# Slots without a lag, gate and up in four parts, one body per weight buffer

## What was changed

- Every slot does all of its gate and up, the transposes for the next slot, then its own down.
- Gate and up are computed in four parts of two feature blocks instead of two halves of four. Two parts share a PSUM bank's two halves; even parts use one pair of banks and odd parts the other. ScalarE's silu and high part, and VectorE's product and low part, go by these parts, with part q's product ahead of part q-1's low part.
- TensorE's code has one looped body for each weight buffer, besides the body of slot 0; the separate body of an expert's first slot and the code behind the loop over fours are gone.
- ScalarE and VectorE load the numbers of a slot's weight pieces at the slot's start. ScalarE splits its pieces ahead of the gated result, where it had done so behind the previous slot's.
- The second buffer of turned rows (`x_first`) and the second down bank (`ps_y_last`) go.

```diff
--- before.py
+++ after.py
@@ -43,6 +43,8 @@
 HALVES = 2
 PPH = NPC // HALVES
 PER_SLOT = 2
+NQ = 4
+QF = FC // NQ
 NBUF = 4
 EPS = 1e-5
 W_SCALE = 2.0 ** 8
@@ -112,12 +114,11 @@
         area_h = sb("area_h", [P, NT * D], F32)
         x_sb = area_h[:, :].rearrange("p (t d) -> p t d", t=NT)
         HW = HF * P
-        silu_g = area_h[:, 0:2 * HW].rearrange("p (h n) -> p h n", h=2)
-        hidden = area_h[:, 2 * HW:4 * HW].rearrange("p (h n) -> p h n", h=2)
+        silu_g = area_h[:, 0:2 * HW].rearrange("p (q n) -> p q n", q=NQ)
+        hidden = area_h[:, 2 * HW:4 * HW].rearrange("p (q n) -> p q n", q=NQ)
         h_hi = area_h[:, 4 * HW:5 * HW].bitcast(F16).rearrange("p (c n) -> p c n", c=FC)
         h_lo = area_h[:, 5 * HW:6 * HW].bitcast(F16).rearrange("p (c n) -> p c n", c=FC)
         x_t = area_h[:, 6 * HW:6 * HW + 2 * P].bitcast(F16).rearrange("p (c n) -> p c n", c=4)
-        x_first = area_h[:, 6 * HW + 2 * P:6 * HW + 4 * P].bitcast(F16).rearrange("p (c n) -> p c n", c=4)
         staged = sb("staged", [P, EW], F32)
         w_hi = sb("w_hi", [P, NBUF * EW], F16)
         w_lo = sb("w_lo", [P, NBUF * EW], F16)
@@ -236,9 +237,9 @@
         ps_token = bank[6][:, 0:NS]
         ps_gates = bank[7][:, 0:2 * NS].rearrange("p (v s) -> p v s", v=2)
 
-        ps_gate, ps_up = [bank[0], bank[2]], [bank[1], bank[3]]
+        ps_gate, ps_up = ([bank[b + 2 * (q & 1)][:, (q >> 1) * QF * P:((q >> 1) + 1) * QF * P] for q in range(NQ)]
+                          for b in range(2))
         ps_y = bank[4][:, 0:D]
-        ps_y_last = bank[6][:, 0:D]
         ps_xt = bank[5][:, 0:2 * P].bitcast(F16).rearrange("p (c n) -> p c n", c=4)
 
 
@@ -294,7 +295,7 @@
 
         xt_done, xt_ready = sem("xt_done"), sem("xt_ready")
         gate_done, up_done, silu_done, hidden_done = sem("gate_done"), sem("up_done"), sem("silu_done"), sem("hidden_done")
-        h_hi_done, h_lo_done, down_half = sem("h_hi_done"), sem("h_lo_done"), sem("down_half")
+        h_hi_done, h_lo_done = sem("h_hi_done"), sem("h_lo_done")
         y_done, y_ready, ring_free = sem("y_done"), sem("y_ready"), sem("ring_free")
         idx_copied, end_copied, next_copied = sem("idx_copied"), sem("end_copied"), sem("next_copied")
...
@@ -785,49 +786,52 @@
 
             act.wait_ge(c_stored, 16 * NG)
 
-            def hidden_parts(s, h, first=False, last=False):
-                act.wait_ge(gate_done, s * 2 + h + 1)
-                act.activation(silu_g[:, h, :], ps_gate[h][:, :], ACT.Silu, scale=1.0 / W_SCALE).then_inc(silu_done, 1)
-                if last and h == 1:
-                    gated(s - 1, y_end[0])
-                act.wait_ge(hidden_done, s * 2 + h + 1)
-                if not first:
-                    act.wait_ge(down_half if h == 0 else y_done, s)
-                act.activation(h_hi[:, h * HF:(h + 1) * HF, :], hidden[:, h, :].rearrange("p (c n) -> p c n", c=HF),
-                               ACT.Copy).then_inc(h_hi_done, 1)
-
-            def gated(s, place=None, rows=ps_y):
-
-                act.wait_ge(y_done, s + 1)
+            def hidden_parts(s, first=False):
+
+                for q in range(NQ + 1):
+                    if q < NQ:
+                        act.wait_ge(gate_done, s * NQ + q + 1)
+                        act.activation(silu_g[:, q, :], ps_gate[q], ACT.Silu, scale=1.0 / W_SCALE).then_inc(silu_done, 1)
+                    if q == 1 and not first:
+                        act.wait_ge(y_done, s)
+                    if q >= 1:
+                        act.wait_ge(hidden_done, s * NQ + q)
+                        act.activation(h_hi[:, (q - 1) * QF:q * QF, :],
+                                       hidden[:, q - 1, :].rearrange("p (c n) -> p c n", c=QF), ACT.Copy).then_inc(h_hi_done, 1)
+
+            def gated(s, place=None):
+
                 if place is None:
                     act.wait_ge(ring_free, s + 1)
                     place = y_ring[:, ds(s & (RING - 1), 1), :].rearrange("p a d -> p (a d)")
-                act.activation(place, rows, ACT.Copy,
-                               scale=slot_gate[:, ds(s, 1)]).then_inc(y_ready, 1)
-
-            def pieces(s):
-
-                start, end = load_pieces(act, s)
+                act.wait_ge(y_done, s + 1)
+                act.activation(place, ps_y, ACT.Copy, scale=slot_gate[:, ds(s, 1)]).then_inc(y_ready, 1)
+
+            def pieces(start, end):
+
                 with act.If(start < end):
                     with act.Fori(start, end) as q:
                         act.wait_ge(stage_ready, (q >> PPH_BITS) + 1)
                         split_high(q)
 
             act.sem_inc(y_ready, 1)
-            for h in range(2):
-                hidden_parts(0, h, first=True)
-            total = load_total(act)
-            pieces(0)
+            hidden_parts(0, first=True)
+            act.wait_ge(ctl_ready, 1)
+            ahead = act.value_load(ctl[0:1, AHEAD:AHEAD + 1], min_val=E - 2, max_val=NSLOT - 2)
+            pieces(*load_pieces(act, 0))
             act.wait_ge(out_ready, 1)
-            with act.Fori(1, total - 1) as s:
-                for h in range(2):
-                    hidden_parts(s, h)
-                gated(s - 1)
-                pieces(s)
-
-            for h in range(2):
-                hidden_parts(total - 1, h, last=True)
-            gated(total - 1, y_end[1], ps_y_last)
+            gated(0)
+            with act.Fori(1, ahead) as s:
+                bounds = load_pieces(act, s)
+                hidden_parts(s)
+                pieces(*bounds)
+                gated(s)
+            bounds = load_pieces(act, ahead)
+            hidden_parts(ahead)
+            pieces(*bounds)
+            gated(ahead, y_end[0])
+            hidden_parts(ahead + 1)
+            gated(ahead + 1, y_end[1])
 
 
         @block.vector
@@ -1098,10 +1102,10 @@
                 ins.then_inc(route, 1)
                 dve.wait_ge(route, steps)
 
-            def rows_out(s, dst=x_t):
+            def rows_out(s):
 
                 dve.wait_ge(xt_done, s + 1)
-                v.tensor_copy(dst, ps_xt).then_inc(xt_ready, 1)
+                v.tensor_copy(x_t, ps_xt).then_inc(xt_ready, 1)
 
             def beside(ins):
 
@@ -1124,7 +1128,7 @@
             beside(v.tensor_scalar(later, iota[:, 0:NS], 2.0, None, ALU.add))
             beside(v.memset(per_slot, float(PER_SLOT)))
             beside(v.memset(split_f[:, 0:1], float(NPC)))
-            beside(v.memset(ctl[:, ENDS:ENDS + 1], -1))
+            beside(v.memset(ctl[:, ENDS:ENDS + 1], 0))
 
             dve.wait_ge(counts_done, 1)
             link(v.tensor_copy(tile_sum[:], ps_tiles.rearrange("p t e -> p e t")))
@@ -1185,7 +1189,7 @@
             v.tensor_scalar(ctl[:, ENDS + 1:ENDS + 1 + E], slots_e[:, 3], -1.0, None, ALU.add).then_inc(ctl_ready, 1)
 
 
-            rows_out(0, x_first)
+            rows_out(0)
             total = load_total(dve)
 
             def places_and_gates():
@@ -1199,34 +1203,36 @@
                 link(v.tensor_tensor(slot_gate[:], ps_gates[:, 1], slot_gate[:], ALU.add))
                 v.tensor_scalar(slot_gate[:], slot_gate[:], 1.0 / (W_SCALE * H_SCALE), None, ALU.mult).then_inc(out_ready, 1)
 
-            def product(s, h, first):
-                dve.wait_ge(up_done, s * 2 + h + 1)
-                dve.wait_ge(silu_done, s * 2 + h + 1)
+            def product(s, q, first):
+                dve.wait_ge(up_done, s * NQ + q + 1)
+                dve.wait_ge(silu_done, s * NQ + q + 1)
                 if not first:
-                    dve.wait_ge(h_lo_done, s * 2 + (h - 1))
-                v.scalar_tensor_tensor(hidden[:, h, :], ps_up[h][:, :], H_SCALE / W_SCALE, silu_g[:, h, :],
+                    dve.wait_ge(h_lo_done, s * NQ + (q + 1 - NQ))
+                v.scalar_tensor_tensor(hidden[:, q, :], ps_up[q], H_SCALE / W_SCALE, silu_g[:, q, :],
                                        ALU.mult, ALU.mult).then_inc(hidden_done, 1)
 
-            def low_part(s, h):
-                dve.wait_ge(h_hi_done, s * 2 + h + 1)
-                v.tensor_tensor(h_lo[:, h * HF:(h + 1) * HF, :], hidden[:, h, :].rearrange("p (c n) -> p c n", c=HF),
-                                h_hi[:, h * HF:(h + 1) * HF, :], ALU.subtract).then_inc(h_lo_done, 1)
-
-            def pieces(s):
-                start, end = load_pieces(dve, s)
+            def low_part(s, q):
+                dve.wait_ge(h_hi_done, s * NQ + q + 1)
+                v.tensor_tensor(h_lo[:, q * QF:(q + 1) * QF, :], hidden[:, q, :].rearrange("p (c n) -> p c n", c=QF),
+                                h_hi[:, q * QF:(q + 1) * QF, :], ALU.subtract).then_inc(h_lo_done, 1)
+
+            def pieces(start, end):
+
                 with dve.If(start < end):
                     with dve.Fori(start, end) as q:
                         split_low(q)
 
             def slot(s, first=False):
-                product(s, 0, first)
+                bounds = load_pieces(dve, s)
+                for q in range(NQ):
```

(122 more changed lines are left out.)

## What the kernel has to compute

```python
logits = jnp.einsum('bth,eh->bte', x, router_w) + router_b      # x here is c
topv, topi = jax.lax.top_k(logits, 2)
gates = jax.nn.softmax(topv, axis=-1)
for e in range(8):
    w = jnp.sum(gates * (topi == e), axis=-1)
    h = silu(x @ gate_w[e].T) * (x @ up_w[e].T)
    acc = acc + (h @ down_w[e].T) * w[..., None]
return x_in + acc
```

## The kernel as it stood

| what | before |
| --- | --- |
| median of 3 runs | 490.76 us (489.68 to 490.98) |
| time of the profiled execution | 493.78 us |
| span in the trace | 490.7 us, 15062 instructions |
| TensorE matmul busy | 433.8 us, 88%, x5172 |
| VectorE busy | 275.7 us, 56% |
| ScalarE busy | 207.9 us, 42% |
| GpSimd busy | 232.6 us, 47% |
| TensorE's part of the chain that ended last | 61%, of it gate/up 39% and down 18% |
| mean of the rows copy by VectorE | 424 ns x36 |
| mean of the high part of half a slot by ScalarE | 630 ns x70 |

### One profiled run, no edit

How to read it: one execution, slowest core, us unless ns; L and a number is a source line. 1 busy time by engine, 2 the same in 40 slices (tenths; PEclk the granted TensorE clock), 3 DMA queues, 4 the chain that set the end, 5 groups by cost and what they waited for, 6 DMA issues and landing times.

```text
span 490.7 us, 15062 instructions
## 1 busy us (share of the span) xinstructions
PE 433.8 (88%) x5172; PEld 388.2 (79%) x5173; DVE 275.7 (56%) x582; ACT 207.9 (42%) x352; POOL 232.6 (47%) x296
## 2 busy tenths in 40 slices
PE   2788879999998989999999999967999998999970
PEld 2356757777854789999999999966899997999960
DVE  1799867887539455555555555552356566343420
ACT  2723444555561035555554545443154545333320
POOL 4966756566756204535454544441154544434331
PEclk9989978999999699999999999999799999999995
DMA  7997261010004403355425543551416521212121
GB/s 238 349 322 275 66 229 42 19 43 23 33 33 150 162 1 104 82 161 163 112 79 158 162 106 89 160 162 25 140 33 162 160 32 36 29 31 32 29 32 11
DMA packets 18042, 52.43 MB, mean 107 GB/s; under 512 B 2822, under 2 KB 11398, under 8 KB 15916
## 3 DMA queue, kind: packets, MB, share of 16 engines
q1 hardware_dynamic: 9964, 38.49, 23.1%
q0 software_dynamic: 8048, 13.51, 14.2%
HBM read 45.30 MB, written 8.91 MB: 110 GB/s over the span
## 4 chain that ended last, share of the span: by engine, by line
PE 61%; issue 3%; DVE 1%; DMA 1%; POOL 0%; ACT 0%; POOLq 0%; ACTq 0%; DVEq 0%
PE bank L1445 39%; PE bank L1455 18%; PE bank L1433 2%; PE bank L1423 1%; PE bank L1249 1%; DMA out<-area_n,idx_end 1%; PE bank L1418 1%; DVE area_h L1207 0%; POOL out L638 0%; DVE area_h L1212 0%; ACT area_h L796 0%; ACT area_n L805 0%; DVE scatter_i L1196 0%; DVE slot_gate L1199 0%; DVE slot_gate L1198 0%
## 5 line engine op out<-in xcount | busy, mean ns | idle before, releaser
L1445 PE MATMUL bank<-area_h,w_hi 128*128 128x128 f16 x2240 | 196.8, 222 | 12.0 <-issue 10.7
L1445 PEld LDWEIGHTS bank<-area_h,w_hi 128*128 128x128 f16 x2240 | 154.8, 99 | 15.2 <-issue 11.8
L1445 PE MATMUL bank<-area_h,w_lo 128*128 128x128 f16 x1120 | 156.3, 222 | 0.0
L1455 PE MATMUL bank<-w_hi,area_h 128*128 128x256 f16 x560 | 103.3, 273 | 0.0
L796 ACT ACTIVATE area_h<-area_h 128x512 f16<-128x512 f32 x70 | 44.1, 630 | 127.3 <-DVE area_h L1207 109.8
L1445 PEld LDWEIGHTS bank<-area_h,w_lo 128*128 128x128 f16 x1120 | 87.9, 99 | 0.0
L584 POOL DMA_INDIRECT rows_of<-c_rows,idx_next x33 | 37.0, 1122 | 106.3 <-PE bank L1433 106.3
L1024 DVE SCALAR_TENSOR_TENSOR w_lo<-staged,w_hi (+1 forms) x64 | 60.6, 984 | 40.9 <-ACT w_hi L698 40.9
L1455 PE MATMUL bank<-w_lo,area_h 128*128 128x256 f16 x280 | 76.5, 273 | 2.2 <-issue 2.2
L621 POOL DMA_INDIRECT out<-area_n,idx_now x33 | 52.7, 1597 | 28.3 <-POOL area_n L615 16.2
L1212 DVE TENSOR_TENSOR area_h<-area_h 128x512 f16<-128x512 f32 x70 | 48.1, 688 | 25.5 <-ACT area_h L796 25.5
(11 more groups left out here) (202 smaller groups left out, 569.1 us busy)
## 6 DMA issues: line engine op xcount, KB each, us to landing
staged<-in_moe_w SPq DMA_DIRECT2D x16, 1536.0 KB, 7.0
c_rows<-w_lo SPq DMA_DIRECT2D x8, 256.0 KB, 2.2
area_h<-in_x SPq DMA_DIRECT2D x1, 1536.0 KB, 17.6
area_x<-in_x_cols SPq DMA_DIRECT2D x5, 256.0 KB, 2.8
w_hi<-in_mlp_w SPq DMA_DIRECT2D x1, 768.0 KB
w_lo<-in_int_w SPq DMA_DIRECT2D x1, 768.0 KB, 12.9
area_x<-in_x_cols SPq DMA_DIRECT2D x1, 768.0 KB, 16.1
w_hi<-in_id_rows SPq DMA_DIRECT2D x1, 576.0 KB, 19.6
```

The lines of the kernel that those rows point to most:

```text
L1445: last = mm(ps[:, f * P:(f + 1) * P], part[:, col:col + P], rows[:, xp * KC + k, :], start=(i == 0), stop=(i == 3 * KC - 1))
L1455: last = mm(y, hid[:, f, :], w[:, at:at + D], start=(f + i == 0), stop=(f == FC - 1 and i == 2))
```

## Forecast, written ahead of the run

TensorE was taken to bound the kernel where the change acts. From 490.8 us, 10 for holes and their clock and 1 for head and tail came off, 2 for bubbles were added: about 482 us, range 476 to 490.

## Timing with the edit

Faster: a run takes 2.4% less time than it did.

The changed kernel takes 478.7 us (median of 4 runs, 478.46 to 479.46) against 490.75 us before: the ratio is 0.9761, 95% interval 0.9743 to 0.9779, so 12.05 us are gone. The time varies from run to run in the front of the kernel as well, ahead of the slots: the first gate matmul starts at 169.68 us in the trace of before and between 166.5 and 168.6 us in the five others.

A forecast was written before the change was run, and what follows sets the result against it.

The forecast's parts named there:

- TensorE bounds the slots: Where the change acts, TensorE sets the pace: 35 slots of about 8.2 us each, work the change neither adds nor removes.
- the holes are jumps to code that is not loaded: TensorE's holes between slots and in the last down product come from jumps to unloaded code; about 10 us gone.
- the jump back over the fours remains: TensorE's jump back to the start of the loop over fours stays, at about 4 us and its clock.
- The clock behind the holes: A hole lowers TensorE's clock, put at 1 to 2 us for each of the first two holes.
- head and tail may give 1 us: The kernel's head and tail may give 1 us more.
- most slots have no bubble: Without the lag, VectorE's last part takes about 1.8 us, TensorE needs it after about 2.2; 2 us allowed over all slots.
- VectorE's chain is close: After the last up matmul VectorE needs about 1.8 us; TensorE has about 2.2 us of work before needing the result.
- The sum: 490.8 - 10 for holes and clock - 1 for head and tail + 2 for bubbles, about 482 us.
- The way to the other side: Handovers 0.8 us longer stall each of 35 slots some 0.4 us, and holes remain: about 500 us; slower 0.14.

## Review

### Why the prediction was right, and where one of its steps missed

The main cause of the 12.05 us: TensorE no longer jumps to code that has to be loaded. Its four holes at such jumps took 12.9 us before, and the slots behind the two longest lost another 4.5 us to a lower clock. With the old code layout alone put back into the changed kernel, the time was 488.22 us instead of 478.7, with holes of 3.39, 4.42 and 1.42 us at two skipped bodies and the jump back. The 2.4 us that this run stays under its runs of before (490.61 us) are about the hole of 2.19 us inside the last down product, behind the jump out of the loop, which it cannot have.

- That TensorE bounds the slots and that one takes 8.2 us: right. Slots start 8.20 us apart before and after.
- That the holes are jumps to code that is not loaded: right. They came back with the layout alone, at the same three places, and the packets of the instruction queue went from 10 to 24 (23 before). With all eight experts' bodies in a row, without jump back and skipped bodies, they stayed away (475.25 us), though 14 packets were loaded.
- That the jump back over the fours remains, at about 4 us and its clock: wrong, and this is the step that failed. TensorE's branch back took 3.51 us before, over eight bodies of a slot, and 0.23 us after, over four. Behind it the instruction queue loaded ten packets before and one after, though all four bodies run again: with four bodies their code is still held. Of the hole of 4.00 + 0.25 us, 1.57 us are left, and they are no load of code and no wait for VectorE, which the profile names: TensorE's sequencer loads two slot numbers (0.31 us each), checks them and sets up the loop, 2.2 us from the end of the branch on. The clock stayed at 1.00. The Trainium skill, "Runtime: NRT & Kernel Launch", section "Instruction fetch mechanics", states 128 KiB or 2048 instructions for TensorE, loaded in 16 KiB blocks. By that figure, as an estimate, four bodies of 124 matmuls and 124 weight loads (992 instructions) fit with room to spare, and eight (1,984, and the waits and branches on top) are at the limit; the branches of 0.23 and 3.51 us agree. The same section of the Trainium skill warns that a taken branch to a target outside the current two blocks has to wait for a load. No wait of that kind shows in the jump back over four bodies; there the measurement decides.
- The clock behind the holes: the first slot lost 1.4 us, as the forecast had it; the second lost 3.1 us where 1 to 2 us were allowed, and that went with its hole, which the forecast had kept.
- That head and tail may give 1 us: wrong. The hole behind slot 0 went from 1.32 to 1.20 us, and from the last down matmul to the end it is 12.8 us in both traces. (The 2.2 us in the last down product were counted apart, and did go.)
- That most slots have no bubble, with 2 us allowed over all: right in kind, too small in size. A steady slot has none: VectorE's last low part came 1.5 us after the last up matmul (1.8 us were forecast), 0.5 us before TensorE needed it. What came new are a wait of 0.72 us for VectorE, six holes of 0.16 to 0.20 us at changes of expert, and about 1.3 us of longer matmul runs behind the holes: 3.1 us against the 2 us allowed, none of it from the down product's wait for its own slot. That VectorE's chain is close was right too: with two parts for four, TensorE stood 1.16 us in 34 slots and the kernel took 519.79 us.
- The sum took off 9 us, to 482 us, and the time fell by 12.05 us, to 478.7 us. The jump back gave 2.7 us of hole and 3.1 us of clock that the sum had kept; head and tail gave 0.9 us less, and the small holes took 1.1 us more. So the sum came as near as it did in part by luck, as misses of both signs offset each other.

The way to the other side was stalls in every slot and holes that come from loading a body and not from skipping it. Neither came: the unrolled kernel, which goes through the most bodies in a row, has the shortest holes.

### What to carry to other kernels

Where TensorE is full, read its idle time with the releaser "issue" beside the branches of the program and the packets of the instruction queue: a forward jump over a body, a jump back over much code and a jump out of a loop each cost 1.4 to 4.4 us here, and the long ones a slower clock in the slot behind as well. Fewer bodies, or bodies that follow one another without jumps, avoid this; where TensorE went straight on into new code, the holes were 0.11 us or less, but for two waits for VectorE. Check a releaser that the profile names against the time at which what it gives was really needed: the 1.57 us that were left at the jump back were work of the sequencer, with two loads of numbers, and they are gone in the kernel with its bodies in a row, which took 475.25 us against 478.7. A change in the order of the work that makes such a layout possible can be worth its price even where it speeds up no slot: here the lag could go because four parts keep VectorE's chain behind the last up matmul at 1.5 us, less than the 2.0 us until TensorE needs its end.

### What the runs showed of the hardware

- A branch to code that is held takes TensorE's sequencer about 0.21 to 0.23 us, and no hole in TensorE's matmuls comes of it within an expert; one to code that is not held took 1.6 to 3.5 us, or about 0.35 us with TensorE stopped for 2.1 to 4.4 us up to three matmuls behind it.
- A load of one number from the control rows takes the sequencer 0.31 us; two of them, with checks and the set-up of the loop, behind a jump back left TensorE idle for 1.57 us.
- A hole of 3.4 us or more costs more than its length: in the slot behind it the granted clock was 0.84 to 0.86 in two cases and 0.73 to 0.75 in two others, part of the time at 1.2 instead of 2.4 GHz, while behind the holes of 2.07, 1.57 and 1.42 us it stayed at 1.00.
- A packet of 16 KB of the instruction queue takes 0.9 to 1.5 us in these traces, and work went on 1.3 to 1.5 us after the end of one, but a hole took up to 4.4 us; what fills the rest of it was not shown.
- Instructions of half the width took 62% of the time on VectorE (425 of 685 ns, 426 of 688 ns) and 65 to 66% on ScalarE (383 of 584, 412 of 630 ns).
